# Row maxima into the query rows of an attention kernel: a VectorE turn and a trip over DRAM in place of a TensorE product

**Profiler page.** One profiled execution on the slowest core, in us unless ns is written; L12 is line 12 of the kernel. 1 busy time (PEld: TensorE's weight loads), 2 busy tenths in 40 slices (PEclk: granted clock), 3 DMA queues, 4 the chain that ended last, 5 costly groups with the idle time before them and its releaser, 6 DMA issues.

```text
span 1517.8 us, 49367 instructions
## 1 busy us (share of the span) xinstructions
PE 1505.2 (99%) x21992; PEld 1099.8 (72%) x21992; DVE 1345.0 (89%) x1423; ACT 1197.2 (79%) x2210; POOL 345.0 (23%) x345
## 2 busy tenths in 40 slices
PE   8999999999999999999999999999999999999998
PEld 3344688888888888887777777777777777775476
DVE  5569999999999999999999999999999999998597
ACT  3338888888888888888888888888888888888845
POOL 2510222132211311122213221042212000000165
PEclk9999999999999999999999999999999999999999
DMA  7723111121112100121112111111111212000133
GB/s 233 246 93 129 42 23 23 23 78 23 23 23 79 23 12 14 23 79 23 23 23 78 23 23 24 50 31 23 23 23 23 38 23 35 5 2 2 29 70 125
DMA packets 62260, 72.48 MB, mean 48 GB/s; under 512 B 36512, under 2 KB 46496, under 8 KB 60256
## 3 DMA queue, kind: packets, MB, share of 16 engines
q1 hardware_dynamic: 61504, 68.94, 19.2%
q10 hardware_dynamic: 544, 0.39, 0.1%
HBM read 28.55 MB, written 13.11 MB: 27 GB/s over the span
## 4 chain that ended last, share of the span: by engine, by line
PE 97%; DVE 1%; ACT 0%; DMA 0%; SPq 0%; issue 0%; POOL 0%; POOLq 0%; DVEq 0%; ACTq 0%
PE score_ps L650 29%; PE ring_ps L561 29%; PE pv_ps L594 29%; PE score_ps L538 3%; PE ring_ps L620 2%; PE score_ps L730 2%; PE pv_ps L714 1%; PE score_ps L714 1%; PE pv_ps L538 1%; PE score_ps L548 1%; DVE tile_max L1146 0%; DMA w_qk_s<-w_first 0%; PE ring_ps L730 0%; ACT probs L819 0%; PE ring_ps L548 0%; DMA q_stack<-rope 0%
## 5 line engine op out<-in xcount | busy, mean ns | idle before, releaser
L1146 DVE TENSOR_REDUCE tile_max<-ring_ps 128x1 f32<-128x1024 f32 x1024 | 1208.9, 1216 | 128.9 <-PE ring_ps L561 123.9
L819 ACT ACTIVATE probs<-score_ps 128x512 f32<-128x512 f32 x2048 | 1110.7, 598 | 203.8 <-PE score_ps L650 146.0
L650 PE MATMUL score_ps<-q_stack,k_stack 99*32 99x512 bf16 x8192 | 890.4, 380 | 0.5 <-ACT probs L819 0.5
L561 PE MATMUL ring_ps<-k_stack,q_stack 96*32 96x512 bf16 x8192 | 742.6, 379 | 0.7 <-DMA q_stack<-rope 0.5
L594 PE MATMUL pv_ps<-probs,v_aug 128*32 128x512 f32 x4096 | 589.2, 592 | 0.0
L650 PEld LDWEIGHTS score_ps<-q_stack,k_stack 99*32 99x32 bf16 x8192 | 418.3, 95 | 150.6 <-issue 80.3
L561 PEld LDWEIGHTS ring_ps<-k_stack,q_stack 96*32 96x32 bf16 x8192 | 402.2, 97 | 164.4 <-issue 105.6
L594 PEld LDWEIGHTS pv_ps<-probs,v_aug 128*32 128x32 f32 x4096 | 222.2, 111 | 15.2 <-ACT probs L819 0.3
L930 POOL TENSOR_TENSOR neg_cuts<-neg_max,zeros 128x16 bf16<-128x16 f32 x31 | 6.9, 222 | 600.1 <-DVE neg_max L1120 600.1
L923 POOL TENSOR_TENSOR v_aug<-v_all,b_v_s 128x256 f32<-128x256 f32 x32 | 23.4, 732 | 237.3 <-PE pv_ps L594 217.0
L943 POOL TENSOR_TENSOR ctx_part<-ctx_turn,recip 128x256 f32<-128x256 f32 x32 | 20.4, 638 | 237.5 <-DVE recip L1174 237.5
(11 more groups left out here) (109 smaller groups left out, 551.3 us busy)
## 6 DMA issues: line engine op xcount, KB each, us to landing
qk_raw<-probs SPq DMA_DIRECT2D x28, 256.0 KB, 3.8
rope<-qk_raw SPq DMA_DIRECT2D x7, 1024.0 KB, 4.8
rope<-qk_raw SPq DMA_DIRECT2D x14, 512.0 KB, 7.1
q_stack<-rope SPq DMA_DIRECT2D x31, 192.0 KB, 3.7
k_stack<-rope SPq DMA_DIRECT2D x31, 192.0 KB, 4.2
xz<-x_tok SPq DMA_DIRECT2D x2, 2048.0 KB, 11.9
q_stack<-rope SPq DMA_DIRECT2D x31, 128.0 KB, 3.8
k_stack<-rope SPq DMA_DIRECT2D x31, 128.0 KB, 3.7
```

What stands on the lines that cost most here:

```text
L561: mm = pe.matmul(ring_ps[k % 2][g:g + VCOLS, c * TOK:(c + 1) * TOK], q_stack[0:ROWS, buf, qt * P + g:qt * P + g + VCOLS], k_stack[0:ROWS, ...
L650: mm = pe.matmul(score_ps[n % SCORE_BANKS][g:g + VCOLS, :], k_stack[0:ROWS_M, h % STACKS, kt * P + g:kt * P + g + VCOLS], queries[:, j], s ...
L819: act.activation(probs[:, kt % 2, j, :], score_ps[n % SCORE_BANKS][:, :], ACT.Exp, scale=SCALE).then_inc(exps_done, 1)
L1146: dve.reduce_max(tile_max[:, h % 2, unit // 2, unit % 2:unit % 2 + 1], slot[:, :], AX.X)\
```

**Old kernel.**

| | before |
|---|---|
| time of the profiled execution | 1519.59 us |
| its span | 1517.8 us |
| TensorE busy | 1505.2 us (99%) |
| VectorE busy | 1345.0 us (89%) |
| ScalarE busy | 1197.2 us (79%) |
| GpSimd busy | 345.0 us (23%) |
| TensorE's share of the chain that ended last | 97% |
| mean granted TensorE clock | 0.999 |

**Task.**

```python
# x: (2, 2048, 256) float32; 16 heads of 16 channels
def attention(x):
    q, k, v = x @ Wq + bq, x @ Wk + bk, x @ Wv + bv      # split into heads: (b, 16, 2048, 16)
    q = q * cos_pos + rotate_half(q) * sin_pos
    k = k * cos_pos + rotate_half(k) * sin_pos
    probs = softmax(einsum('bhqd,bhkd->bhqk', q, k) / sqrt(16))
    return einsum('bhqk,bhkd->bhqd', probs, v)           # heads joined again

x = layernorm(x + attention(x))
x = layernorm(x + gated_ffn(x))    # sigmoid(xr @ Wr.T) * (relu(xk @ Wk.T) ** 2 @ Wv.T)
```

**Change tried.** The maxima run four cycles ahead (`LEAD`) where they ran three: the opening makes eight units of the next head where it made six, and the last unit of a head falls into cycle 11 of the period before, where it fell into cycle 12. The two TensorE products with the identity and the copy by ScalarE go, and with them one item of the score ring for each head. VectorE turns the parts (with a fourth part of zeros, 128 by 64 bf16) in blocks of 32 by 32, behind the first maximum of cycle 12. SyncE stores the turned block in DRAM, waits for the store to land, and loads it back in two transfers of two rows each into the query stack.

```diff
-LEAD = 3
+LEAD = 4
 EARLY = 2 * LEAD
-NEG_CYCLE = TILES - LEAD + 1
+NEG_CYCLE = TILES - LEAD
+NEG_LOADS = 2
...
+        if kt == NEG_CYCLE and h + 1 <= LAST:
+            ops.insert(1, ("negs", h + 1, 0))
...
-OPENING += [("max", 1, 0), ("max", 1, 1), ("neg", 0, 0)] + [("max", 1, u) for u in range(2, EARLY)]
+OPENING += [("max", 1, 0), ("max", 1, 1), ("negs", 0, 0)] + [("max", 1, u) for u in range(2, EARLY)]
...
-    return h * UNITS + kt * BLOCKS + j + h + (h < LAST and (kt, j) >= neg_place(h + 1))
+    return h * UNITS + kt * BLOCKS + j
...
+    neg_d = nc.dram_tensor("neg_turned_rows", (2, P, NEG_LOADS, VCOLS), BF16, kind="Internal").ap()
...
-        neg_cuts = sb("neg_cuts", [P, PARTS, TILES], BF16)
-        neg_rows = sb("neg_rows", [P, P], BF16)
+        neg_cuts = sb("neg_cuts", [P, PARTS + 1, TILES], BF16)
+        neg_turned = sb("neg_turned", [P, 2, NEG_LOADS, VCOLS], BF16)
...
             def load_neg(h):
-                if h == 0:
-                    sp.wait_ge(ring_freed, RING_CREDIT + FIRST_NEG_READ)
-                else:
-                    sp.wait_ge(exps_done, SCORE_BANKS + neg_item(h) + 1)
-                sp.dma_start(q_stack[ROWS:ROWS_M, h % STACKS, :], neg_rows[0:PARTS * TILES, :])\
-                    .then_inc(neg_in[h % STACKS], DMA)
+                sp.wait_ge(neg_flipped, h + 1)
+                sp.dma_start(neg_d[h % 2], neg_turned[:, h % 2]).then_inc(neg_out, DMA)
+                sp.wait_ge(neg_out, (h + 1) * DMA)
+                rows = neg_d[h % 2].rearrange("(i a t) n q -> n a t i q", i=P // VCOLS, a=2)
+                for n in range(NEG_LOADS):
+                    dst = q_stack[ROWS + 2 * n:ROWS + 2 * n + 2, h % STACKS, :]
+                    sp.dma_start(dst.rearrange("a (t i q) -> a t i q", i=P // VCOLS, q=VCOLS), rows[n])\
+                        .then_inc(neg_in[h % STACKS], DMA)
...
-            def negatives(h, bank):
-                pe.wait_ge(neg_cut, h + 1)
-                rows = neg_cuts[:, :, :].rearrange("p a t -> p (a t)")
-                for g in range(0, PARTS * TILES, VCOLS):
-                    top = min(g + VCOLS, PARTS * TILES)
-                    mm = pe.matmul(bank[g:top, 0:P], rows[:, g:top], id16[:, :], start=True, stop=True)
-                return mm
...
-                pe.wait_ge(neg_in[h % STACKS], (h // STACKS + 1) * DMA)
+                pe.wait_ge(neg_in[h % STACKS], neg_loaded(h))
...
-                        if h < LAST and (kt, j) == neg_place(h + 1):
-                            n = neg_item(h + 1)
-                            pe.wait_ge(exps_done, n + 1)
-                            negatives(h + 1, score_ps[n % SCORE_BANKS]).then_inc(scores_ready, 1)
...
-            def copy_neg(h):
-                n = neg_item(h)
-                act.wait_ge(scores_ready, n + 1)
-                act.wait_ge(neg_in[(h - 1) % STACKS], ((h - 1) // STACKS + 1) * DMA)
-                act.copy(neg_rows[0:PARTS * TILES, :], score_ps[n % SCORE_BANKS][0:PARTS * TILES, 0:P])\
-                    .then_inc(exps_done, 1)
...
             def cut_maxima(h):
                 pool.wait_ge(neg_ready, h + 1)
+                after(pool, neg_flipped, h)
...
+            def flip_negatives(h):
+                dve.wait_ge(neg_cut, h + 1)
+                after(dve, neg_out, (h - 1) * DMA)
+                dve.transpose(neg_turned[:, h % 2].rearrange("p n q -> p (n q)"),
+                              neg_cuts[:, :, :].rearrange("p a t -> p (a t)")).then_inc(neg_flipped, 1)
```

More of the change, by code:

```diff
@@ L114 @@
 OPENING = [("max", 0, u) for u in range(MAX_UNITS)] + [("cut", 0, 0)]
-OPENING += [("max", 1, 0), ("max", 1, 1), ("neg", 0, 0)] + [("max", 1, u) for u in range(2, EARLY)]
+OPENING += [("max", 1, 0), ("max", 1, 1), ("negs", 0, 0)] + [("max", 1, u) for u in range(2, EARLY)]
 HELD_BACK = (("max", 0, MAX_UNITS - 1), ("max", 1, 1), ("max", 1, 2), ("max", 1, 3), ("max", 1, 4))
 def ring_len(ops):
-    return sum(kind in ("max", "neg") for kind, _, _ in ops)
+    return sum(kind == "max" for kind, _, _ in ops)
 RING_BASE = [ring_len(OPENING)]
-FIRST_NEG_READ = ring_len(OPENING[:OPENING.index(("neg", 0, 0)) + 1])
 for _h in range(ALL_HEADS):
@@ L127, with neg_loaded @@
 RING_TOTAL = RING_BASE[ALL_HEADS]
-def neg_place(h):
-    return NEG_CYCLE, BLOCKS - 1 if h < LAST else 0
 def item(h, kt, j):
-    return h * UNITS + kt * BLOCKS + j + h + (h < LAST and (kt, j) >= neg_place(h + 1))
-def neg_item(h):
-    return item(h - 1, *neg_place(h)) - 1
+    return h * UNITS + kt * BLOCKS + j
+def neg_loaded(h):
+    return (h // STACKS + 1) * NEG_LOADS * DMA
 def stacked(h):
@@ L291, in build @@
         neg_cut = sem("neg_cut")
+        neg_flipped = sem("neg_flipped")
+        neg_out = sem("neg_out")
         recip_ready = sem("recip_ready")
@@ L582, in ring_ops @@
                         k += 1
[L583 to L587, removed]
             def pv(h, kt):
@@ L691, in _ @@
             pe.wait_ge(evacuated, BLOCKS)
-            for k, op in enumerate(op for op in OPENING if op[0] != "cut"):
+            for k, op in enumerate(op for op in OPENING if op[0] == "max"):
                 for _ in ring_ops([op], k):
@@ L814, in period @@
                     for j in range(BLOCKS):
-                        if h < LAST and (kt, j) == neg_place(h + 1):
-                            copy_neg(h + 1)
                         n = item(h, kt, j)
@@ L913, in _ @@
             pool.memset(minus_half[:, :], -0.5)
+            pool.memset(neg_cuts[:, PARTS, :], 0.0)
             pool.memset(v_aug[:, :, :, HEAD_DIM + 1:VCOLS], 0.0)
@@ L1123, in ring_reads @@
                             cut_last()
+                    elif kind == "negs":
+                        flip_negatives(h)
                     elif kind == "turn":
@@ L1142, in ring_reads @@
                         k += 1
[L1143 to L1150, removed]
+                        if unit == 0:
+                            after(dve, neg_ready, h - 1)
+                        dve.reduce_max(tile_max[:, h % 2, unit // 2, unit % 2:unit % 2 + 1], slot[:, :], AX.X)\
+                            .then_inc(ring_freed, 1)
+            def flip_negatives(h):
[3 more added lines that the diff above has]
+                              neg_cuts[:, :, :].rearrange("p a t -> p (a t)")).then_inc(neg_flipped, 1)
             def cut_last():
```

**Estimate beforehand.** TensorE was taken to bound the kernel, holding 97% of the chain of waits. The terms 1.7 - 1.8 - 0.4 - 0.65 gave about -1.2 us, to 1518.1 us, range 1516.4 to 1521.5.

**After the run.** Change in run time: -0.18%.

The changed kernel takes 1516.12 us (median of 14 runs, 1515.56 to 1517.03), the kernel before, run beside it, 1518.82 us. The ratio is 0.9982 with a 95% interval of 0.9975 to 0.9989: 2.7 us faster, between 1.7 and 3.8 by the interval. The forecast was 1518.1 us within 1516.4 to 1521.5; the gain was forecast at 1.2 us.

What follows compares the result with a forecast made beforehand.

Steps and rivals of the forecast that it cites:

- the price of the products: Middle heads, TensorE: two 128-column identity products make three cycles 0.06 us longer than plain ones; removal saves 1.8 us over 30 heads.
- the lead: Opening: two units move in at 1.23 us each, first period starts about 2.2 us later, less some 0.5: 1.7 us lost.
- head 0's product: Opening: the product and copy of head 0 go, giving back some 0.5 us of the later start.
- one more cycle without maxima: Late end: one more cycle runs without maxima, 2.18 us in place of 2.60, 0.4 us won.
- the wait on the last cut: Late end: TensorE's cycle waiting for the last cut took 2.83 us; without that wait 0.65 us come back.
- the trip over DRAM stays hidden: Before each head: turn ends about 7 us ahead, store and two loads take 5 to 6 us, so nothing waits.
- The strongest way to a slower kernel: Each of 31 heads: trip takes 8 us, TensorE waits 1 us, about 1549 us; slower by over 0.2% had chance 0.17.
- VectorE and ScalarE do not count: Middle heads: ScalarE's copy gives nothing back; the VectorE turn, some 0.2 us a head, fits into idle time.

**Why the prediction was wrong.**

**The main cause.** The kernel got faster because two 128-column products left TensorE's stream in every head. A head takes 41.55 us in place of 41.68, and heads 1 to 29 take 1204.85 us in place of 1208.65. With the pair of products alone put back into the changed kernel, with no copy and no bank of their own, these 29 heads took 1208.58 us again, and the time went from 0.9982 of the kernel before (0.9975 to 0.9989) to 1.0009 of it (0.9999 to 1.0018).

**The step that failed: the price of the products.** The prediction held that the two products cost little, because they take 128 columns on part of the array. It took their price from the three cycles around them, 7.86 us where three cycles without them (plain cycles) take 7.80, and put 0.06 us a head, 1.8 us in all. That is right for the cycle that holds them: 2.656 us beside 2.6015 us, 0.055 us. But the yardstick was itself slowed. The plain cycles of the kernel before, all far from the products, took 2.6015 us on average where they take 2.5967 us without them, and fifteen of those in each of 29 heads are 2.1 us more, beside 1.7 us in the cycles that hold the products. The prediction compared the products' cycle with its neighbours, which carry the other, larger half of the price, and read the neighbours as the floor. It got 1.8 us where 3.8 us were to be had.

**Why the neighbours pay is in part open.** A block is made by four products, one on each of four groups of 32 columns of TensorE. In the kernel before, the four products of a value block start 0.08 to 0.16 us apart in a middle head, and weight loads are busy for 1099.8 us; in the changed kernel the four start within 0.011 us in every head, and about as many loads, overlapping, are busy for 650.9 us. So slow cycles and groups out of step go together from kernel to kernel, but the one does not make the other. In head 0 of the kernel before the four start within 0.015 us and the loads are busy for 42% of the time, as after, and the plain cycles still take 2.603 us; with the longer lead alone, a stretch of head 5 has the four 0.134 us apart and cycles of 2.597 us.

What the runs do narrow down is which work brings the slow cycles. With the pair put back in each head the plain cycles took 2.6012 us. With four such products in each head, one on each group, they took 2.600 us, so an uneven share of the groups is not needed. With another whole score block in each head, four products of 512 columns, a head cost 0.217 us more, the length of the block, and the plain cycles took 2.597 us from head 5 on. An uneven beginning needs no short product: in that execution head 0 was uneven ahead of anything added. So uneven cycles can end by themselves where the added work is like the work around it, and did not end for good where two or four short products came in every head. That it is their shortness, and not that they read other operands, was not separated. A single pair in the opening left the heads even in the one execution that was profiled (1516.55 us), but five of ten timed runs of that kernel took 1517.9 to 1519.0 us, so a lasting effect in other executions is not ruled out.

What inside TensorE does this stays open. The loads of the weights for the short products take 92 to 94 ns in the two runs that had them back in each head, and by an estimate from the long ones, 217 ns for 512 columns, 128 columns should take 217 x 128 / 512 = 54 ns, so a load may not fit behind a short product; that is argued only. The Trainium skill, on the page "TensorE: Matmul & The Clock Gate", section "Back-to-back issue gap", says that the spacing in a stream is set by the weight load and the matmul together, and gives about 56 ns for 128 columns alone and 81 ns with the load. The 55 ns by which the products' cycle exceeds its neighbours agree with the first figure.

**What held: the lead.** The maxima run four cycles ahead in place of three, so the opening makes two more units (a unit is the scores of 128 queries by 1024 keys, whose maxima VectorE takes). The prediction had this delay the first head by 2.2 us, and 0.5 us come back with head 0's product, 1.7 us in all. With the lead alone head 1 came 2.26 us later, with the turn and the trip alone 0.55 us earlier, and with both 1.71 us later. At the other end it had 0.4 us for one more cycle without maxima; the lead alone gave 0.40 us. It had 0.65 us for the wait on the last cut; that cycle did fall from 2.83 to 2.18 us, but the last head became 0.28 us longer, so 0.84 us came back of 1.05. The traces show where: in cycle 11 of heads 7, 15, 23 and 31 of the changed kernel one exponential starts 0.28 us late; the first three times the next cycle is shorter by as much, in the last head nothing makes up for it, and in the kernel before no such start falls into the last head. What makes it late is open.

**What held: the trip over DRAM stays hidden.** The strongest way to a slower kernel was a trip (store, wait, two loads) that outlasts the time to the next head. The prediction put the turn about 7 us ahead of the next head and the trip at 5 to 6 us. In the changed kernel a head starts 7.5 us after its turn begins, and no instruction waits for the rows. With the turn and the trip at a lead of three cycles the start came 4.9 us after the turn began, 27 heads had their first weights wait, and the time was 1.0001 of that of before. Heads 1 to 29 took 1209.31 us in place of 1204.85; six of them lost 3.7 us to the wait, and the loss ate all that the products had given back. So neither part of the change gains alone. The lead alone takes 1.0009 of the time of before (1.0000 to 1.0019), the trip alone 1.0001 (0.9992 to 1.0010), and both together 0.9982: the lead's cost buys the hiding of the trip, and the trip's gain is what pays for it. The Trainium skill, on the page "DMA: Bandwidth & Descriptors", section "Rules for kernel authors", tells one to issue a transfer early and wait for it late, so that its fixed cost overlaps; the two leads agree, with no wait at 7.5 us and 27 waits at 4.9 us.

**What held: VectorE and ScalarE do not count.** The turn takes 0.245 us a head, and VectorE catches up within two cycles. ScalarE lost 6.9 us of work to no effect: the pair put back without the copy cost as much as the pair and the copy had.

**The base.** The forecast was built on 1519.25 us; beside the changed kernel the kernel before had a median of 1518.82 us. This takes 0.4 us off the forecast, which is more than the 0.3 us by which the time fell short of the range; the gain itself was still put at less than half of the 2.7 us measured.

**What to carry to other kernels.**

Where one engine bounds the kernel and its stream is regular, price a small irregular instruction by the length of a whole period with and without it, not by the cycle that holds it: here the cycles around it paid as much again. Look at an unevenness of some thousandths of a microsecond among cycles that should be equal: over all cycles it was over half of what the products cost. And where a quantity goes with a loss from kernel to kernel, as the distance of the groups does here, look inside one trace before calling it the cause. Count a trip over DRAM to the landing of its last load, and give it the lead before judging it: the same trip was worth nothing at three cycles and 2.7 us at four.

**What the runs showed of the hardware.**

- TensorE's stream of 32-column products on four groups has an even cycle of 2.597 us here, which it kept from head 1 to head 29 in the profile of the changed kernel, and to which it came back by itself within five heads with a whole block added in each. With two or four products of 128 columns once in 16 cycles the other cycles average 2.600 to 2.602 us.
- The busy time of weight loads (1099.8 us with the products, 650.9 without, at 21992 and 21928 loads of 95 to 111 ns each) is a reading of how well the four groups are in step, not of work, and not of the length of a cycle either: cycles of 2.603 us stand beside loads busy for 42% of the time, and cycles of 2.597 us beside 85%.
- A store of 16 KB in pieces of 128 bytes to DRAM landed in 1.4 us (median, at most 2.3), and store, wait and two loads of short pieces took about 4.9 us from the start of the turn to the first weights that use them, in the heads of the kernel with a lead of three cycles.
